# Both halves' transposes and the slot-filling products placed together in TensorE's turn of a graph layer kernel

## The diff under test

In TensorE's turn the transposes of the second half move from behind the third plain tile (`plain(2)`) to directly behind those of the first half, and the slot-filling products move from behind the fifth plain tile to behind the transposes. ScalarE copies the second half's high part directly behind the first half's, ahead of the copy of the third plain tile. VectorE and GpSimd keep their order, and no instruction is added or removed.

```diff
@@ TensorE, one turn
                     plain(1)
                     if a is not None:
                         transpose_difference(a, 0)
+                        transpose_difference(a, 1)
+                    if u + 2 < U:
+                        fill_slots(u + 2)
                     plain(2)
-                    if a is not None:
-                        transpose_difference(a, 1)
                     plain(3)
                     if a is not None:
                         correction(a, 0)
                     plain(4)
-                    if u + 2 < U:
-                        fill_slots(u + 2)
                     if a is not None:
                         correction(a, 1)
@@ ScalarE, one turn
                     plain(tiles[0:2])
                     if a is not None:
                         difference_high(a, 0)
-                    plain(tiles[2:3])
-                    if a is not None:
                         difference_high(a, 1)
-                    plain(tiles[3:4])
+                    plain(tiles[2:4])
                     if pair_at(u + 1) is not None:
                         extras_high(u + 1)
```

## What the kernel has to compute

```python
summed = segment_sum(x[src], dst, num_segments=n)
cnt = segment_sum(ones(E), dst, num_segments=n)
aggr = summed / maximum(cnt, 1.0)[:, None]
h = aggr @ W_l.T + b_l + x @ W_r.T
mu, var = mean(h, axis=0), mean(square(h - mu), axis=0)
h_norm = (h - mu) * rsqrt(var + EPS) * gamma + beta
x = layernorm(x + relu(h_norm), axis=-1)
```

## The kernel as it stood

| | |
|---|---|
| median of 3 runs | 2498.21 us (2496.45 to 2499.74) |
| the profiled execution, span | 2497.9 us |
| PE busy | 1733.5 us (69%) |
| DVE busy | 1957.2 us (78%) |
| ACT busy | 1471.2 us (59%) |
| POOL busy | 1405.9 us (56%) |
| PE busy in the 300 us from 900 to 1200 us | 298.82 us |
| DVE busy in the same stretch | 253.43 us |
| ACT busy in the same stretch | 152.95 us |
| mean busy share of the DMA engines there | 0.85 |
| PE clock granted from 0 to 1700 us | 1.00 of full speed |

### Its profile

The page is one execution under the profiler, slowest core; times in us unless marked ns, Lnnn a source line. Parts: engine busy times, 40 slices in busy tenths (PEclk is TensorE's granted clock), DMA queues, the critical chain, the costliest instruction groups (busy, mean ns, idle before and its releaser), DMA issues. The chain is left out here.

```text
span 2497.9 us, 29809 instructions
## 1 busy us (share of the span) xinstructions
PE 1733.5 (69%) x9412; PEld 1409.4 (56%) x9412; DVE 1957.2 (78%) x3473; ACT 1471.2 (59%) x2848; POOL 1405.9 (56%) x688
## 2 busy tenths in 40 slices
PE   7999999999999999999999999998300000000000
PEld 5788888888888888888888778886100000000000
DVE  7846888888888888888888788887787777666665
ACT  4343555455555554555455545553499998788786
POOL 6034555555656555655646555556496566566564
PEclk9999999999999999999999999999655555555555
DMA  5567888888887888888888888888999999999997
GB/s 191 163 214 226 259 269 257 280 243 273 274 277 240 272 276 255 263 268 265 269 258 253 267 272 262 256 263 252 382 402 426 426 426 426 425 426 421 409 420 311
DMA packets 125248, 750.28 MB, mean 300 GB/s; under 512 B 20778, under 2 KB 20778, under 8 KB 65695
## 3 DMA queue, kind: packets, MB, share of 16 engines
q1 hardware_dynamic: 71422, 615.82, 65.7%
q0 software_dynamic: 53664, 132.51, 20.8%
HBM read 512.70 MB, written 246.22 MB: 304 GB/s over the span
## 5 line engine op out<-in xcount | busy, mean ns | idle before, releaser
L585 PE MATMUL pd<-wc_hi,x_hi 128*128 128x512 f32 x1564 | 625.4, 400 | 18.0 <-DVE wc_lo L1000 15.2
L812 ACT ACTIVATE h_out<-pd 128x512 f32<-128x512 f32 x391 | 233.8, 598 | 653.0 <-PE pd L587 652.9
L587 PE MATMUL pd<-wc_hi,x_lo 128*128 128x512 f32 x1564 | 612.4, 392 | 0.0
L586 PE MATMUL pd<-wc_lo,x_hi 128*128 128x512 f32 x1564 | 610.4, 390 | 0.0
L1478 POOL DMA_INDIRECT h_scratch<-zz,si x156 | 320.3, 2053 | 422.9 <-DVE xe_lo L1160 196.5
L1503 POOL TENSOR_TENSOR hx<-hx,scale_b 128x2560 f32<-128x2560 f32 (+2 forms) x73 | 339.3, 4662 | 203.9 <-DMA hx<-h_scratch 203.9
L585 PEld LDWEIGHTS pd<-wc_hi,x_hi 128*128 128x128 f32 x1564 | 294.1, 188 | 76.8 <-issue 16.2
L587 PEld LDWEIGHTS pd<-wc_hi,x_lo 128*128 128x128 f32 x1564 | 293.7, 188 | 63.8
L586 PEld LDWEIGHTS pd<-wc_lo,x_hi 128*128 128x128 f32 x1564 | 294.6, 188 | 57.7
L1428 POOL DMA_INDIRECT xn<-x,gi x156 | 292.1, 1873 | 47.7 <-issue 44.9
L960 ACT ACTIVATE hx<-hx,nr,rs 128x512 f32<-128x512 f32 x295 | 214.4, 802 | 74.7 <-DVE nr L1351 74.7
(11 more groups left out here) (252 smaller groups left out, 3494.7 us busy)
## 6 DMA issues: line engine op xcount, KB each, us to landing
raw<-xT_whole SPq DMA_DIRECT2D x78, 1280.0 KB, 7.8
h_scratch<-h_out SPq DMA_DIRECT2D x78, 1280.0 KB, 11.2
hx<-x SPq DMA_DIRECT2D x78, 1280.0 KB, 20.6
hs<-h_scratch SPq DMA_DIRECT2D x76, 1280.0 KB, 8.0
hx<-h_scratch SPq DMA_DIRECT2D x59, 1280.0 KB, 15.4
out<-hx SPq DMA_DIRECT2D x59, 1280.0 KB, 18.1
h_out<-h_scratch SPq DMA_DIRECT2D x18, 1280.0 KB, 15.4
out<-h_out SPq DMA_DIRECT2D x18, 1280.0 KB, 18.1
```

Of the source, the lines that this page charges most:

```text
L585: pe.matmul(pd[i][0:n, :], hi, wc["hi"][:, kc, :], start=kc == 0, stop=False)
L586: pe.matmul(pd[i][0:n, :], hi, wc["lo"][:, kc, :], start=False, stop=False)
L587: last = pe.matmul(pd[i][0:n, :], lo, wc["hi"][:, kc, :], start=False, stop=kc == KC - 1)
L812: act.activation(h_out[0:n, b, t, :], pd[(b + t) % 2][0:n, :], ACT.Copy).then_inc(s_ev, 1)
```

## Measured

Change in run time: +0.37%.

The changed kernel takes 2510.32 us (median of 4 runs, 2508.82 to 2511.25) beside 2498.57 us: a ratio of 1.0037, 95% interval 1.0024 to 1.0051. It is 6 to 13 us slower. The prediction was 2492 us, range 2479 to 2508.

A forecast was written before the change was run, and what follows sets the result against it. TensorE was taken to bound the changed stage, busy over 99% of the time from 300 to 1700 us. The terms -14 - 6 + 11 + 5 gave -4 us or a little more: 2492 us, range 2479 to 2508.

The forecast's parts named there:

- The gains: TensorE's loop: most of 14 us of waits regained, and about 6 us from one return less to a plain tile.
- waits for the low extras and the low parts: TensorE's waits, 11.1 us for first extras products and 3.1 us for first corrections; most of the 14 us expected back.
- one return less: TensorE's return from transposes to a plain tile, 0.31 instead of 0.23 us; one less in 78 turns gives about 6 us.
- The loss that was computed: Second transposes stall 1.4 us for VectorE's second difference when four low parts stand between the differences; 8 turns, 11 us.
- VectorE would catch up: VectorE's wait of up to 4.11 us for the second half's high part shrinks by about a tile, 3 us.
- the other late turns: Late turns beyond the 8 have at most about 0.1 us of room; with slot products delaying tile three, 5 us lost.
- The way to the other side: VectorE does not catch up; twenty late turns stall TensorE about 1 us each, 2515 us; slower overall given 0.28.
- 0.6 us that tile three comes later: Slot products moved early put tile three, and with it the high extras, 0.6 us later; part of the 5 us estimate.

## Looking back

### Why the prediction was wrong

The main cause of the measured outcome: with the second half's transposes directly behind the first's, TensorE, which has hardly any idle time in the loop, stands still for VectorE's second difference. Its weight loads wait 25.8 us for it in 19 turns of the whole loop, where before that wait was 1.1 us. The slot products behind it lengthen that wait. What shows it: with the slot products put back the wait from 300 to 1700 us was 17.3 us and the kernel took 2503.8 us; with, in addition, 1.48 us of one-hots moved from ahead of the second difference to behind it, the wait was 1.9 us and the time 2489.7 us, 11 us less than the kernel before (ratio 0.996) and 20 us less than the changed kernel on the same chip.

- **The gains were sized about rightly.** The prediction took back most of 14 us of waits for the low extras and the low parts, and 6 us for one return less from small products to a plain tile. From 150 to 1770 us of the trace the two waits fell from 15.1 to 3.1 and from 8.7 to 5.4 us, 15 us in all; undisturbed turns became about 0.10 us shorter, about 7 us over the loop. The count of returns was off: three stood in a turn before, and one is left. With only the transposes together, one return less, turns were 0.08 us shorter (21.53 and 18.81 us against 21.60 or 21.61 and 18.89), with only the slot products moved 0.06 us, so the two do not add up in full.
- **The loss that was computed was right.** In the 8 turns with low parts between the two differences a stall of 1.4 us each was forecast; it is 1.43 to 1.44 us in each of the seven between 300 and 1700 us, and 1.50 us in the eighth.
- **The step that failed is that VectorE would catch up.** The prediction saw that VectorE had waited for the second half's high part (it read up to 4.11 us; the longest of these waits is 6.6 us), and concluded that, with this wait gone, VectorE would run ahead and the other late turns would cost no more than 5 us. They cost about 14 us, in 11 turns of the whole loop. VectorE catches up where the low extras had been late, so that this wait of TensorE went, but not in one turn of every ten: the one behind two turns that have low parts at their last place.

  VectorE waits 88 us less for the high parts of the differences from 300 to 1700 us, and then 56 us more for the high part of the extras, which ScalarE makes behind its copy of the fourth plain tile, at TensorE's pace. In these turns VectorE still begins the first difference over 3 us after the first spread, as it had before the change: in one of them the second matmul of the spread starts at 414.68 us and the difference at 417.80 us in the kernel before, 420.37 and 423.81 us in the changed one. Then the second transposes began 3.2 us after the first (420.81 and 424.01 us) and nothing was seen of it; now they wait 1.4 to 1.8 us in each of the seven such turns between 300 and 1700 us. These and one other turn are 11.4 of the 21.5 us of the wait.

  The trace of the kernel before had this loss in it: in the seven turns its second difference ended 1.0 to 2.9 us after the time at which the second four transposes would start directly behind the first four (0.43 us after these, as in the changed kernel's undisturbed turns), 12.7 us in all, beside 11.1 us measured.
- **The way to the other side was named.** The prediction's strongest path to a slower kernel was that VectorE does not catch up, in twenty late turns at 1 us each, 2515 us. It came about in part: in fewer turns and at more each, on top of the 8 turns that were forecast.
- **The high extras alone were not the limit either.** With them made ahead of the third and fourth tile, VectorE's wait for them fell from 84.8 to 5.8 us, but the wait of the second transposes stayed at 21.4 us, since VectorE then waited one step on, at the sum that takes the gathered rows (34.3 us put down to the gather, 48.5 us without a releaser in the profile).
- **The slot products are a delay here, and could be more.** The prediction priced them as 0.6 us that tile three comes later. That is what they are in the changed kernel: in the seven late turns the wait is 7.3 us in all with them put back and 11.1 us with them moved. What it did not see is that they need the one-hots, which VectorE finishes directly ahead of the second difference. Moved alone they wait 17.3 us for them, and the kernel took 2514.9 us (ratio 1.0045, 1.003 to 1.0061); in its trace, of a run of 2518.1 us, about 5 us come from a lower granted clock. Behind the second transposes that wait is covered by the other, so the two losses don't add: transposes alone 1.0014, slot products alone 1.0045, both 1.0037 and, measured again, 1.0042.

The Trainium skill, "TensorE: Matmul & The Clock Gate", section "Step-by-step: what each phase is for", says that matmuls stay in program order and only weight loads are pulled ahead. The trace agrees: while the second transposes wait, 1.27 us in the turn shown, neither the slot products nor the third plain tile behind them is begun. This is why a wait of one small group costs the whole engine its length.

In the profiled executions, 2.0 us of the 9.2 us between the spans lie ahead of the loop: its first spread starts at 175.22 instead of 173.22 us (the first of the loop's spreads; the 230 us given above for the loop's start is too late), and the granted clock from 100 to 120 us was 0.91 instead of 1.00. It does not come with every kernel that has the change: the one with both moves and the high extras early had 1.00 there and its first spread at 172.78 us, the one with the slot products put back 1.00 and 173.44 us, while the 2489.7 us kernel had 0.91 and 174.63 us, and the changed kernel's second trace 0.91 and 174.68 us. With one trace of the kernel before, how often it occurs without the change is not shown.

### What to carry to other kernels

When operations are moved forward on a full engine, compute for each, turn by turn of the schedule, when its operand is ready, and take it from the producer's timeline as it stands; the idle time that a change takes from the producer is only worth something if the producer's next input isn't paced by the full engine as well. Grouping small products saves on the returns to large ones, here 0.1 us a turn, and takes away the large one that stood between as cover: look for work on the producer that can change places with the needed result, and move just enough to fill its wait. Moving all of the one-hots (3.4 us) gave other waits in its place, moving the second of their two instructions (1.48 us) gave 14 us.

### What the runs showed of the hardware

Four float32 transposes (128 columns) followed by a plain matmul take 0.35 us from their first start to the plain one's, 88 ns each, beside 227 ns for a matmul of 512 columns in the same stream. In the changed kernel the granted clock in the loop fell once: after waits of the weight loads of 2.07 and 1.50 us, 23 us apart, it was 0.80 from 244 to 248 us and 0.77 from 248 to 252 us, a mix of the two levels (2.4 and 1.2 GHz), and that turn took 21.89 us where its like later on take 20.2 us. The other waits in the loop of up to 1.75 us, some also in two turns in a row, cost no such fall. With the slot products moved alone the clock fell three times in the loop, after waits of 1.69, 1.97 and 2.03 us (0.61 from 840 to 844 us, 0.50 from 1253 to 1256 and from 1666 to 1669 us), and each such turn was 1.6 us longer than its wait explains; a wait of 2.02 us in the same trace, and one of 2.27 us in the changed kernel's second trace, left it at 1.00. The length of the last wait alone does not decide it in these traces.
